# Two graph layers over 100,000 nodes: regrouped message products, two early turns, and indirect DMAs with no bound

## The edit

A pair of groups of four slots had eight products of 288 columns each; it now has five pieces, four of 504 columns and one of two times 144 columns, so a chunk has 10 pieces in place of 16 (12 matmuls on TensorE). The first two half turns of the second stage are issued before the carry, and the scans of the node degree move into the first stage. The gathers of both layers and the scatter of updated rows have no bound: the table is longer by a row of its own for every edge that was skipped, the three surplus partitions of an index tile hold source indices, and since a gather now writes all 128 partitions of the ring, SyncE writes the root bias into its three surplus rows again after each target gather, and TensorE waits for that write.

```diff
+
+PIECES = (((0, 0, 14),), ((0, 14, 28),), ((0, 28, 32), (1, 28, 32)), ((1, 0, 14),), ((1, 14, 28),))
...
+AHEAD = 2
+T_AHEAD = sum(len(turn(h, first=True)) for h in range(AHEAD))
+
...
-    x1_table = nc.dram_tensor("x1_table", [N, F], F32, kind="Internal").ap()
+    x1_table = nc.dram_tensor("x1_table", [N + NB * P * SE + (ROWS - P) * SE, F], F32, kind="Internal").ap()
...
-        index_set = sem("index_set"); root_b_in = sem("root_b_in"); surplus_in = sem("surplus_in")
+        root_b_in = [sem(f"root_b_in{j}") for j in range(NJ)]; surplus_in = sem("surplus_in")
...
-            sp.dma_start(ring[P:ROWS, :, :].rearrange("a j (s f) -> a (j s) f", f=F),
-                         root_b.rearrange("(a b f) -> a b f", a=1, b=1).to_broadcast([ROWS - P, NJ * CE, F])).then_inc(root_b_in, 16)
-            sp.wait_ge(index_set, 2)
+            def surplus_of_src(j):
+                sp.dma_start(index[P:ROWS, j, :], src[j * 3 * CE:(j + 1) * 3 * CE].rearrange("(r s) -> r s", r=ROWS - P)).then_inc(index_in[j], 16)
             for j in range(NJ):
                 index_load(src, 0, j, None)
+                surplus_of_src(j)
...
                     index_load(dst if more else src, b + 1 if more else 0, j, (NB + b + 1) * DMAS)
+                    sp.dma_start(ring[P:ROWS, j, :].rearrange("a (s f) -> a s f", f=F),
+                                 root_b.rearrange("(a b f) -> a b f", a=1, b=1).to_broadcast([ROWS - P, CE, F])).then_inc(root_b_in[j], 16)
...
                 for s in range(CE):
                     pool.indirect_dma_start(
                         out=ring[0:ROWS, j, s * F:(s + 1) * F], out_offset=None, in_=table,
-                        in_offset=bass.IndirectOffsetOnAxis(ap=index[0:ROWS, j, s:s + 1], axis=0),
-                        bounds_check=last_row, oob_is_err=False).then_inc(ring_dma[j], 16)
-
-            def gather_phase(table, phase, used):
+                        in_offset=bass.IndirectOffsetOnAxis(ap=index[0:ROWS, j, s:s + 1], axis=0)).then_inc(ring_dma[j], 16)
+
+            def gather_phase(table, earlier, used):
                 with pool.Fori(0, NB) as b:
                     for j in range(NJ):
-                        pool.wait_ge(index_in[j], 16 * NB * phase + 16 * (b + 1))
+                        pool.wait_ge(index_in[j], earlier + 16 * (b + 2))
                         pool.wait_ge(ring_used, NC * used + b * NJ + j + 1)
                         gather(table, j)
 
-            pool.wait_ge(root_b_in, 16)
...
-                pool.wait_ge(index_in[j], 16 * NB + 16 * (b + 1))
+                pool.wait_ge(index_in[j], 16 * NB + 16 * (b + 2))
...
                     pool.indirect_dma_start(
                         out=x1_table[:, :], out_offset=bass.IndirectOffsetOnAxis(ap=index_out[0:ROWS, j, s:s + 1], axis=0),
-                        in_=rows_out[0:ROWS, j, s * F:(s + 1) * F], in_offset=None,
-                        bounds_check=last_row, oob_is_err=False).then_inc(rows_landed[j], 16)
+                        in_=rows_out[0:ROWS, j, s * F:(s + 1) * F], in_offset=None).then_inc(rows_landed[j], 16)
...
-            gather_phase(x1_table[0:N, :], 2, 2)
+            gather_phase(x1_table[0:N, :], 2 * NB * 16, 2)
...
-            def values(j, g, pieces):
+            def values(j, pair, pieces):
                 for q in pieces:
                     at, bank = vq.next()
                     pe.wait_ge(v_done, vq.room)
-                    mm(V[bank][0:P, 0:KS * F], hT[:, HE[j], g * P:(g + 1) * P], w0_bd[:, q * KS * F:(q + 1) * KS * F],
-                       start=True, stop=True).then_inc(v_ready, 1)
+                    to = 0
+                    for half, lo, hi in PIECES[q]:
+                        g, n = 2 * pair + half, 4 * KS * (hi - lo)
+                        i = mm(V[bank][0:P, to:to + n], hT[:, HE[j], g * P:(g + 1) * P], w0_bd[:, 4 * KS * lo:4 * KS * hi],
+                               start=True, stop=True, skip_group_check=True)
+                        to += n
+                    i.then_inc(v_ready, 1)
...
                 rows_T(0); rows_T(1)
-                weigh(0, 0)
+                weigh(0, 0, 1)
                 t = center_rows(0)
                 dense(1)
-                weigh(0, 1, 2)
                 centred(0, t)
+                weigh(0, 2)
                 t_1 = center_rows(1)
-                weigh(0, 3); weigh(1, 0, 1, 2, 3); weigh(2, 0)
+                weigh(0, 3, 4); weigh(1, 0)
                 rows_T(2)
                 t_2 = center_rows(2)
                 centred(1, t_1)
-                weigh(2, 1)
                 dense(2)
-                weigh(2, 2, 3); weigh(3, 0, 1, 2, 3)
+                weigh(1, 1, 2, 3, 4)
                 centred(2, t_2)
...
+                    pe.wait_ge(root_b_in[at["e2"][0]], (b + 1) * 16)
                     product(hT[:, 0, :], root_bd[:, :], plus=ring[0:P + 1, at["e2"][0], :], t_at=t["e2"], frees=ring_used)
...
-            pe.wait_ge(v_done, 12 * NC + CREDIT)
             tq.restart(); cq.restart(); fq.restart()
-            for h in range(HALVES):
+            for h in range(AHEAD):
+                b_turn(0, turn(h, first=True))
+            tq.restart()
+            pe.wait_ge(tails_ready, 1)
...
+            pe.wait_ge(v_done, 2 * len(PIECES) * NC + CREDIT)
+            tq.restart()
+            for h in range(AHEAD, HALVES):
                 b_turn(0, turn(h, first=True))
...
-                def products_of(g):
-                    rq.next()
-                    dve.wait_ge(msgs_done, rq.room)
-                    for q in range(4):
+                def products_of(pair, *pieces):
+                    for q in pieces:
                         at, bank = vq.next()
                         dve.wait_ge(v_ready, at + 1)
-                        to = (g % 2) * KS * GF + q * KS * F
-                        v.tensor_tensor(products[0:P, to:to + KS * F].rearrange("p (o k) -> p o k", k=KS),
-                                        V[bank][0:P, 0:KS * F].rearrange("p (o k) -> p o k", k=KS),
-                                        basis[0:P, bass.ds((cv * CE + 4 * g + q) * KS, KS)].unsqueeze(1).to_broadcast([P, F, KS]),
-                                        ALU.mult).then_inc(v_done, 1)
-                    pending.append((g, at))
+                        half, lo, hi = PIECES[q][0]
+                        n = 4 * len(PIECES[q])
+                        v.tensor_tensor(products[0:P, half * KS * GF:half * KS * GF + n * KS * F].rearrange("p (t o k) -> p t o k", t=n, k=KS)[:, :, lo:hi, :],
+                                        V[bank][0:P, 0:n * KS * (hi - lo)].rearrange("p (t o k) -> p t o k", t=n, k=KS),
+                                        basis[0:P, bass.ds((cv * CE + 8 * pair + 4 * half) * KS, n * KS)].rearrange("p (t k) -> p t k", k=KS)
+                                        .unsqueeze(2).to_broadcast([P, n, hi - lo, KS]), ALU.mult).then_inc(v_done, 1)
+                        if q in (2, 4):
+                            pending.append((2 * pair + q // 2 - 1, at))
                 def sum_of():
                     g, at = pending.pop(0)
+                    rq.next()
                     dve.wait_ge(v_done, at + 1 + CREDIT)
                     v.tensor_reduce(msgs[0:P, bass.ds(cv * W + g * GF, GF)],
                                     products[0:P, (g % 2) * KS * GF:(g % 2 + 1) * KS * GF].rearrange("p (c k) -> p c k", k=KS),
                                     AX.X, ALU.add).then_inc(msgs_done, 1)
+                def summed_before():
+                    dve.wait_ge(msgs_done, rq.at + 1 + CREDIT)
                 back = cv is not None
-                if back: products_of(0)
+                if back: products_of(0, 0, 1, 2)
                 if x: at = spread(0)
-                if back: products_of(1); sum_of()
+                if back: products_of(0, 3); sum_of(); products_of(0, 4)
                 if x: relu_rows(0, at)
-                if back: sum_of(); products_of(2)
+                if back: sum_of(); summed_before(); products_of(1, 0, 1)
                 if x: at = spread(1)
-                if back: products_of(3)
-                if x: relu_rows(1, at); at = spread(2)
-                if back: sum_of(); sum_of()
+                if back: products_of(1, 2, 3)
+                if x: relu_rows(1, at)
+                if back: products_of(1, 4)
+                if x: at = spread(2)
+                if back: sum_of(); sum_of(); summed_before()
                 if x: relu_rows(2, at)
-
...
+            def degrees():
+                step(v.tensor_tensor_scan(degree[0:P, :], cont[0:P, :], ones[0:P, 0:1].to_broadcast([P, TE]), 0.0, ALU.mult, ALU.add))
...
-                    v.tensor_copy(index_out[0:P, j, :], scatter_to[0:P, bass.ds(c * CE, CE)]).then_inc(x1_ready, 1)
+                    v.tensor_copy(index_out[:, j, :], scatter_to[:, bass.ds(c * CE, CE)]).then_inc(x1_ready, 1)
...
+            def a_block(b, first, last=False):
+                for w in range(2 if last else NJ):
```

(143 more changed lines are left out.)

4 lines of the change are left out of this document (2 added, 2 removed).

## The program it belongs to

```python
# layer 0: h = relu(layernorm(x)); one message per edge, mean over the edges of a target
messages = jnp.einsum('ek,ei,kio->eo', basis, h[src], weight)      # 9 basis values, 32 -> 32 features
out = jnp.zeros((100000, 32)).at[dst].add(messages)
out = out / jnp.maximum(degree, 1.0)[:, None] + h @ root_w.T + root_b
x1 = x + out
# layer 1: h = relu(layernorm(x1)); attention of 8 heads over the same edges and a loop on each node
alpha = leaky_relu(a_src[src] + a_dst[dst], 0.2)
attn = softmax of alpha over the edges of each dst
msg = segment_sum(xp[src] * attn[..., None], dst).mean(axis=1) + bias_gat
y = layernorm(msg + h) * g1 + be1
x2 = x1 + layernorm(relu(y @ w1 + b1) @ w2 + b2 + y) * g2 + be2
```

## Where the time went without the edit

| | |
|---|---|
| time, median of 3 runs | 4181.42 us (4180.01 to 4188.12) |
| the profiled execution's own time, and its span | 4183.69 us, 4181.8 us |
| busy: TensorE matmul, weight load | 2317.2 us (55%), 1684.4 us (40%) |
| busy: VectorE, ScalarE, GpSimd | 1741.2 us (42%), 846.1 us (20%), 2032.4 us (49%) |
| mean granted TensorE clock | 0.699 of full speed |
| DMA | 121.96 MB in 116,559 packets, mean 29 GB/s |

### One profiled run, no edit

One profiled execution on the slowest core, in us unless ns is written; L12 is line 12 of the kernel. 1 busy time (PEld: TensorE's weight loads), 2 busy tenths in 40 slices (PEclk: granted clock), 3 DMA queues, 4 the chain that ended last, 5 costly groups with the idle time before them and its releaser, 6 DMA issues.

```text
span 4181.8 us, 33658 instructions
## 1 busy us (share of the span) xinstructions
PE 2317.2 (55%) x10718; PEld 1684.4 (40%) x10718; DVE 1741.2 (42%) x3340; ACT 846.1 (20%) x1616; POOL 2032.4 (49%) x2011
## 2 busy tenths in 40 slices
PE   0455565664554546464555577516766566567662
PEld 0344344453443434343444455314544344324331
DVE  3345455566232223232222233213354566676551
ACT  0211111121221212121212123112332112302120
POOL 7435344442445353535353533665544425735566
PEclk9777777776666666666656667657777777678675
DMA  2112112111001010101010100101110100000000
GB/s 49 37 48 56 46 49 57 51 41 51 22 21 26 20 28 21 28 20 28 21 32 23 27 25 20 27 11 28 25 43 13 23 9 18 26 14 27 22 23 9
DMA packets 116559, 121.96 MB, mean 29 GB/s; under 512 B 51152, under 2 KB 82035, under 8 KB 116410
## 3 DMA queue, kind: packets, MB, share of 16 engines
q1 hardware_dynamic: 52413, 91.70, 6.8%
q0 software_dynamic: 64000, 28.40, 4.8%
HBM read 60.15 MB, written 64.31 MB: 30 GB/s over the span
## 4 chain that ended last, share of the span: by engine, by line
PE 33%; another core or an unknown queue 25%; issue 20%; DVE 16%; ACT 5%; POOL 1%; DVEq 0%; ACTq 0%; POOLq 0%
PE V L573 6%; PE C L584 5%; PE V L606 4%; PE C L548 4%; PE T L533 4%; PE V L802 3%; DVE var L1294 2%; ACT sq L967 2%; ACT xT L959 1%; PE C L580 1%; PE C L544 1%; DVE region L1325 1%; DVE region L1616 1%; DVE region L1624 1%
## 5 line engine op out<-in xcount | busy, mean ns | idle before, releaser
L465 POOL DMA_INDIRECT ring<-in_x,index x800 | 802.3, 1003 | 617.4 <-DMA index<-in_src 309.3
L489 POOL DMA_INDIRECT x_table<-region,index_out x400 | 398.1, 995 | 829.6 <-DVE index_out L1515 715.2
L1294 DVE TENSOR_REDUCE var<-sq 125x16 f32<-125x512 f32 x325 | 221.8, 683 | 1241.7 <-ACT sq L967 667.8
L516 POOL DMA_INDIRECT out_rows<-region,scatter_to x400 | 423.2, 1058 | 362.9 <-DVE region L1463 242.6
L465 POOL DMA_INDIRECT ring<-x_table,index x400 | 405.8, 1014 | 330.6 <-PE C L548 125.3
L548 PE MATMUL C<-center,xT 128*125 128x128 f32 x1400 | 244.9, 332 | 455.3 <-issue 268.8
L967 ACT ACTIVATE sq<-C 125x512 f32<-125x512 f32 x300 | 178.9, 596 | 1469.1 <-remote 823.6
L584 PE MATMUL C<-w_c,hid 128*125 128x32 f32 x2400 | 369.7, 313 | 140.0 <-issue 128.5
L573 PE MATMUL V<-xT,w_q 128*128 128x500 f32 x600 | 381.7, 774 | 108.6 <-ACT xT L959 100.4
L584 PEld LDWEIGHTS C<-w_c,hid 128*125 128x125 f32 x2400 | 371.9, 243 | 133.2 <-issue 119.4
L548 PEld LDWEIGHTS C<-center,xT 128*125 128x125 f32 x1400 | 222.8, 237 | 490.9 <-issue 441.6
(11 more groups left out here) (257 smaller groups left out, 3112.1 us busy)
## 6 DMA issues: line engine op xcount, KB each, us to landing
ring<-in_x,index POOLq DMA_INDIRECT x800
nodes<-in_x SPq DMA_DIRECT2D x25, 500.0 KB
x_table<-nodes SPq DMA_DIRECT2D x25, 500.0 KB
x_plain<-nodes SPq DMA_DIRECT2D x25, 500.0 KB
nodes<-x_plain SPq DMA_DIRECT2D x50, 250.0 KB
out_rows<-nodes SPq DMA_DIRECT2D x50, 250.0 KB
x_table<-region,index_out POOLq DMA_INDIRECT x400
ring<-x_table,index POOLq DMA_INDIRECT x400
```

Source lines behind the costliest of these rows:

```text
L465: pool.indirect_dma_start(out=ring[0:ROWS, j, s * F:(s + 1) * F], out_offset=None, in_=table, in_offset=bass.IndirectOffsetOnAxis(ap=index ...
L489: pool.indirect_dma_start(out=x1_table[:, :], out_offset=bass.IndirectOffsetOnAxis(ap=index_out[0:ROWS, j, s:s + 1], axis=0), in_=rows_out ...
L516: pool.indirect_dma_start(out=out[:, :], out_offset=bass.IndirectOffsetOnAxis(ap=scatter_to[0:ROWS, e:e + 1], axis=0), in_=diff[0:ROWS, e ...
L1294: v.tensor_reduce(unit(var, k), slots(squares(k)), AX.X, ALU.add).then_inc(var_ready, 1)
```

## A guess before measuring

The prediction saw no single full engine, with TensorE and VectorE mostly waiting where the change acts. Savings of 22 + 50 + 10 + 10 = 92 us gave about 4090 us, range 3985 to 4185, with 0.76 for faster.

## On the chip

Slower: a run takes 1.2% more time than it did.

The kernel got slower: 4234.51 us median (4198.68 to 4267.21) against 4180.82 us (4158.17 to 4217.75), a ratio of 1.012 (95% interval 1.0076 to 1.0163). The profiled execution took 4203.62 us with a span of 4201.8 us. Ratios here leave out the few executions that ran slower than the others of the same kernel, so they can differ a little from the quotient of the medians.

A forecast was written before the change was run, and what follows sets the result against it.

The forecast's parts named there:

- the one on GpSimd: Dropping the bound touches 1,600 indirect DMAs of about 1 us; a shorter issue disturbs the other engines less, credited 10 us.
- hand-overs: First stage: part of VectorE's 14 us idle per chunk goes with hand-overs and instructions; 2 us per chunk credited, 50 us.
- The regrouped products: First stage, VectorE: six products fewer per chunk save 22 us of fixed cost in 25 chunks, plus 50 us idle time.
- The early turns: Between the stages: first two turns moved ahead of the carry hide their waits, VectorE's own work stays; 10 us saved.
- The strongest way to the other side: Idle time follows transfers, chunks wait 2 us for root-bias rows, added rows lengthen store bursts: about 4230 us; slower 0.16.

## Looking back

### Why the prediction was wrong

The forecast was 4090 us, faster; the kernel took 4234.51 us, slower by 1.2% (0.8 to 1.6%).

**The main cause.** The step that failed is the one on GpSimd: that dropping the bound shortens its indirect DMAs and so disturbs the other engines less, a credit of 10 us. The sign was wrong. A gather takes 944 ns in place of 997 ns on GpSimd without its bound, and with the same gap of 0.30 us behind it one follows the other every 1.25 us in place of 1.30 us. While GpSimd issues such a run of gathers (a burst: indirect DMAs with gaps under 1 us), TensorE, VectorE and ScalarE soon come to a near standstill, and with the bound dropped they stand still more: all three were idle together for 36% to 41% of the time in bursts in the four kernels with no bound at a pitch of 1.25 us, and for 32% to 35% in five that have it at 1.30 us (36% in a sixth, the kernel before with 175 more gathers). Dropping the bound alone, with the rows and root-bias writes that belong to it, cost 2.7% (ratio 1.0266, 108 us). The changed kernel with the bound put back on its gathers alone, with the added rows and root-bias writes kept, took 0.9946 of the time before, so these gathers account for 1.7%. And the changed kernel with its unbounded gathers spread to 1.57 us by a clear behind each took 0.886, with all three idle for 22% of the time in bursts, with more work on GpSimd and the same rows moved. So the spacing of the gathers governs the standstills; that the bound acts through its 0.05 us of spacing is an inference that fits in size (an estimate of 2.0% in proportion to the spacing) and was not isolated.

**The path.** The prediction said that GpSimd waits for others in the second stage, so that a shorter issue is worth little by itself. That holds for GpSimd's work, but its bursts set the speed of the engines that are on the path. The sign for it was in the trace of before. Of VectorE's 230 us of idle time ahead of the products, between 300 and 900 us, 168 us lay in GpSimd's bursts, which cover 58% of that stretch; the prediction read that idle time as one of hand-overs. Clearer still, in 75 places TensorE, VectorE and ScalarE stood still together for over 4 us, 627 us in all, and 554 us of it lay in bursts, which cover some 60% of the span.

**The regrouped products.** Ten wide products per chunk in place of sixteen were to save 22 us of VectorE's fixed costs and 50 us of its idle time. The fixed costs came: 7.2 to 6.3 us per chunk, 23 us in 25 chunks. Regrouping the products alone saved 38 us in all (ratio 0.9919, interval 0.9885 to 0.9953), so the idle time gave about 15 us and not 50 (by the interval, between nothing and 24 us). The mechanism was right, and that term too large, by the medians three times.

**The early turns.** Two half turns of the second stage issued ahead of the carry were to save 10 us. Products and turns together, with the bound as before, gave 0.9879 (0.9815 to 0.9942), 0.4% or some 16 us beyond the products alone; the intervals overlap, so the size is not settled. In the two profiled executions the first scatter came 20.8 us sooner with the whole change.

**The strongest way to the other side.** It named 4230 us, but by another cause: idle time that follows transfers, a wait of 2 us per chunk for the root-bias row, and the added rows. That it came close to the measured time is luck. TensorE waited 6.5 us in all for that row, in two places:

```profile
  DMA ring<-in_L_gnn_root_b: 6.5, 2
```

Rows and root bias were still there in the kernel with only the gathers bounded again, which was faster than before. What they and the scatter with no bound cost together is by the medians the step from 0.988 (all of the bound back) to 0.995 (bound on the gathers alone), 0.7%, and the two intervals overlap.

**What stays open.** Which part the bursts and the other engines share is not shown. In the first 9 us of a burst TensorE is busy for 0.66 to 0.87 of the time and later for 0.18 to 0.39, and there single matmuls come at intervals of 2 to 3 us with nothing awaited. That would fit engines that use up the instructions they hold and get new ones late, and the pauses that GpSimd itself showed in a burst when its stream was longer by two semaphore increments per gather fit too, but no run here isolates the supply of instructions. The packets that the profile records do not bear it out in its plain form: on the queue with the larger instruction packets, none of the 82 before and none of the 81 after started inside one of the standstills of over 4 us, which take 15% and 17% of the span, so none of these ended with a packet that had started during it. On the queue with the smaller packets it was 2 of 62 and 4 of 60; which engines either queue serves is not shown, and late instructions that the profile does not record as packets are not excluded. In the run with the long clear the clears are also in the bursts; that the spacing and not the clear did it rests on the two runs of unbounded gathers with a short clear or with semaphore increments behind each, where the pitch stayed at 1.25 us and the time stayed high (1.0181 and 1.0321 of the time before).

### What to carry to other kernels

Before you shorten an indirect DMA on GpSimd, look in the timeline at what the other engines do while it issues: if they run at the start of a burst and then stand still, closer gathers can cost more than they bring, as they did here, even when GpSimd is off the path. The gain lay the other way, in spreading them: 0.45 us of clearing behind each of 1,200 gathers made the changed kernel faster than before by 11%. Idle time put down to no engine ("issue", "remote") should be laid beside the timeline of every other engine before it is credited to hand-overs.

### What was not expected of the hardware

- Dropping the bound of indirect gathers of 128 rows of 128 bytes, which takes 4% off their pitch (1.30 to 1.25 us), cost 1.7% to 2.6% of the whole time, and a pitch of 1.57 us brought the changed kernel to 11% under the time before, while the profile puts the transfers of that queue at 4.9% of the DMA engines' time. In the kernel before, 175 more gathers, 228 us at their pitch, cost 232 us.
- The bound costs GpSimd 53 ns per gather of 128 rows (997 against 944 ns). A scatter went from 982 to 969 ns.
- The gap of 0.30 us between two indirect DMAs takes in a clear of 0.12 us or two semaphore increments without a change of pitch; a clear of 0.45 us shows, with 0.16 us behind it.
- The Trainium skill, in "Runtime: NRT & Kernel Launch", section "Instruction fetch mechanics", says that each engine refills its instructions in blocks of 16 KiB through a DMA queue of its own, and that this is mostly hidden. The trace agrees on the block on one of its two instruction queues, where 81 packets and 1.33 MB are 16.4 KB each; on the other, 62 packets and 0.51 MB are 8.2 KB each. Whether late blocks are what holds the engines in the bursts no run here shows.

```profile
q8 instruction: 81, 1.33, 0.1%
q14 instruction: 62, 0.51, 0.0%
```
